# Rotary embedding in a fused attention and expert kernel: one full-width sine product, with its two partition halves exchanged by a transfer on SyncE's queue

**Trace summary.** The page is one execution under the profiler, slowest core; times in us unless marked ns, Lnnn a source line. Parts: engine busy times, 40 slices in busy tenths (PEclk is TensorE's granted clock), DMA queues, the critical chain, the costliest instruction groups (busy, mean ns, idle before and its releaser), DMA issues. The chain is left out here.

```text
span 2520.6 us, 46112 instructions
## 1 busy us (share of the span) xinstructions
PE 2287.5 (91%) x13826; PEld 1927.6 (76%) x13827; DVE 1639.8 (65%) x3713; ACT 1415.0 (56%) x3549; POOL 953.6 (38%) x953
## 2 busy tenths in 40 slices
PE   5999999999999999999999849799999999899997
PEld 4777777877777787777777748588878888777786
DVE  6777777777787787777777627533334444377666
ACT  4776776777676767767767623333345555423332
POOL 3443444344344444434434300566400000266563
PEclk9999999999999999999999969899999999999999
DMA  8300100010010011001000011544233333434552
GB/s 282 104 18 17 33 26 24 17 33 17 17 33 17 17 33 33 17 17 33 17 17 25 23 64 59 182 160 150 84 98 102 103 102 104 140 126 161 163 164 94
DMA packets 158372, 184.47 MB, mean 73 GB/s; under 512 B 14193, under 2 KB 143730, under 8 KB 158322
## 3 DMA queue, kind: packets, MB, share of 16 engines
q1 hardware_dynamic: 143730, 141.87, 17.5%
q0 software_dynamic: 14592, 41.96, 5.1%
HBM read 98.32 MB, written 85.46 MB: 73 GB/s over the span
## 5 line engine op out<-in xcount | busy, mean ns | idle before, releaser
L841 POOL TENSOR_TENSOR roped<-rope_c,rope_s 128x512 f32<-128x512 f32 x192 | 249.5, 1299 | 391.6 <-DVE rope_s L671 391.6
L960 PE MATMUL sh_h_ps<-sh_xT,shared_w_split 128*128 128x512 f32 x1536 | 387.5, 404 | 6.6 <-DVE sh_xT L1018 6.4
L846 POOL TENSOR_TENSOR kq<-roped,kq 128x512 fp32r<-128x512 f32 x192 | 247.4, 1289 | 319.2 <-ACT kq L461 319.2
L960 PEld LDWEIGHTS sh_h_ps<-sh_xT,shared_w_split 128*128 128x128 f32 x1536 | 291.4, 195 | 69.9 <-issue 6.8
L624 DVE TENSOR_TENSOR pT<-t_ps,pT 128x512 fp32r<-128x512 f32 (+3 forms) x512 | 232.1, 484 | 163.3 <-ACT pT L461 161.7
L312 PE MATMUL s_ps<-kq 128*128 128x512 f32 (+3 forms) x1536 | 327.3, 336 | 9.3 <-POOL kq L846 9.3
L477 ACT ACTIVATE probs<-probs,row_inv 128x512 f32<-128x512 f32 (+3 forms) x512 | 267.4, 562 | 92.6 <-DVE row_inv L638 92.6
L339 PEld LDWEIGHTS o_ps<-pT,v_split 128*128 128x128 f32 x1536 | 239.6, 190 | 88.3 <-DVE pT L624 23.4
L339 PE MATMUL o_ps<-pT,v_split 128*128 128x512 f32 (+3 forms) x1536 | 274.7, 328 | 31.5 <-DVE oT L624 15.6
L461 ACT ACTIVATE pT<-t_ps 128x512 fp32r<-128x512 f32 (+3 forms) x512 | 202.6, 436 | 135.2 <-PE t_ps L325 116.7
L468 ACT ACTIVATE probs<-s_ps,neg_max 128x512 f32<-128x512 f32 (+3 forms) x512 | 267.4, 530 | 10.9 <-DVE neg_max L630 9.5
(11 more groups left out here) (157 smaller groups left out, 3970.0 us busy)
## 6 DMA issues: line engine op xcount, KB each, us to landing
expert_rows<-filler SPq DMA_DIRECT2D x136, 128.0 KB, 1.9
e_x<-expert_rows SPq DMA_DIRECT2D x136, 128.0 KB, 2.0
expert_results<-e_y SPq DMA_DIRECT2D x136, 128.0 KB, 1.7
x_in<-_attn_hidden_states_dram SPq DMA_DIRECT2D x16, 512.0 KB, 4.0
x_res<-_attn_hidden_states_dram SPq DMA_DIRECT2D x16, 512.0 KB, 4.3
x<-yn SPq DMA_DIRECT2D x16, 512.0 KB, 3.2
xn<-wkv_in SPq DMA_DIRECT2D x16, 512.0 KB, 3.2
sh_x_in<-xn SPq DMA_DIRECT2D x16, 512.0 KB, 5.0
```

Source lines behind the costliest of these rows:

```text
L841: pool.tensor_tensor(roped[:, r, :], rope_c[:, r, :], rope_s[:, r, :], ALU.add).then_inc(rope_sum, 1)
L846: pool.tensor_tensor(kq[:, parity, j, LO, :], roped[:, r, :], kq[:, parity, j, HI, :].bitcast(F32), ALU.subtract).then_inc(kq_lo, 1)
L960: mm = pe.matmul(bank[:], w[:, a, k, m * P:(m + 1) * P], xT[:, c, k, :], start=(n == 0), stop=(n == 3 * KC - 1))
```

**Old kernel.**

| | before |
|---|---|
| time, median of 3 | 2526.81 us |
| the profiled execution: its own time / its span | 2522.28 us / 2520.6 us |
| granted TensorE clock, mean | 0.976 |
| PE, busy in the span | 2287.5 us, 91% |
| DVE, busy | 1639.8 us, 65% |
| ACT, busy | 1415.0 us, 56% |
| POOL, busy | 953.6 us, 38% |
| rope_c product (L663), 128 partitions | x192, median 691 ns |
| rope_s products (L670, L671), 64 partitions each | x192 each, medians 693 and 683 ns |
| GpSimd's sum roped (L841) | x192, median 1283 ns |

**Task.**

```python
def _rotate_half(x):
    x1, x2 = (x[..., :x.shape[-1] // 2], x[..., x.shape[-1] // 2:])
    return jnp.concatenate((-x2, x1), axis=-1)
...
q = q * cos + _rotate_half(q) * sin
k = k * cos + _rotate_half(k) * sin
...
attn = jnp.einsum('bhtd,bhsd->bhts', q, k) * scale
attn = jnp.where(causal, -jnp.inf, attn)
attn = jax.nn.softmax(attn, axis=-1)
out = jnp.einsum('bhts,bhsd->bhtd', attn, v)
```

**Change tried.** The sine product is taken at the full width of 128 partitions, the same partitions in and out, with a table whose sign is turned. Two transfers of 64 partitions each on SyncE's queue then write its upper half to the lower half of `rope_swapped` and its lower half to the upper; `rope_swapped` is the idle half of an input buffer. GpSimd's sum waits for the transfers too. On VectorE the sine product comes first and the cosine product right behind it, and the places of the products in VectorE's order change. SyncE's work is cut into steps, with the 136 stores of zeros spread over the four steps of the first block.

```diff
+        rope_swapped = wq_in[:, :, T:2 * T]
...
+            def swap_halves(pair, j, parity):
+                n = pair * 3 + j
+                r = (parity * 3 + j) % 2
+                half = D // 2
+                sp.wait_ge(sin_ready, n + 1)
+                sp.dma_start(rope_swapped[0:half, r, :], rope_s[half:D, r, :]).then_inc(swapped[r], 16)
+                sp.dma_start(rope_swapped[half:D, r, :], rope_s[0:half, r, :]).then_inc(swapped[r], 16)
...
             def work(b, first, last):
+                for p in range(NP):
+                    def swap_next(j):
+                        if not (last and p == NP - 1):
+                            swap_halves(b * NP + p + 1, j, (p + 1) % 2)
+                    if p == 0 and not last:
+                        sp.wait_ge(xn_ready, b + 1)
+                        sp.dma_start(x_in[:], rows_of(x_rows, b + 1)).then_inc(x_loaded, 16)
+                    swap_next(0)
+                    swap_next(1)
+                    if p == 2 and not first:
+                        sp.wait_ge(x1_ready, b)
+                        sp.dma_start(rows_of(x1_rows, b - 1), yn[:]).then_inc(x1_stored, 16)
+                    if p == 2:
+                        sp.dma_start(x_res[:], rows_of(x_rows, b)).then_inc(res_loaded, 16)
+                    swap_next(2)
+                    if first:
+                        sp.wait_ge(filler_ready, 1)
+                        for n in range(p * TILES // NP, (p + 1) * TILES // NP):
+                            sp.dma_start(xs[n * P:(n + 1) * P, :], filler[:]).then_inc(xs_filled, 16)
+                    if p == 3 and not first:
+                        sp.wait_ge(xn2_ready, b)
+                        sp.dma_start(rows_of(xn2_rows, b - 1), xn2_sb).then_inc(xn2_stored, 16)
...
-            def rotate_cos(pair, j, parity, unit, bank):
+            def rotate(pair, j, parity, unit, bank):
...
                 wait_if_any(dve, rope_sum, n - 1)
-                dve.tensor_tensor(rope_c[:, r, :], bank[:], tables[:, t, :], ALU.mult)
-
-            def rotate_sin(pair, j, parity, unit, bank):
...
-                dve.tensor_tensor(rope_s[0:half, r, :], bank[half:D], tables[0:half, t + 1, :], ALU.mult)
-                dve.tensor_tensor(rope_s[half:D, r, :], bank[0:half], tables[half:D, t + 1, :],
-                                  ALU.mult).then_inc(ring_free, 1)
...
+                dve.tensor_tensor(rope_s[:, r, :], bank[:], tables[:, t + 1, :], ALU.mult).then_inc(sin_ready, 1)
+                dve.tensor_tensor(rope_c[:, r, :], bank[:], tables[:, t, :], ALU.mult).then_inc(ring_free, 1)
...
                     row_max(b, p, 0)
                     if before:
                         pT_low(pb, pp, 3)
-                    rotate_next(0, rotate_cos)
+                    rotate_next(0)
                     row_max(b, p, 1)
                     inverse(b, p, 0)
                     if before:
                         pT_low(pb, pp, 4)
                     if p == 1 and not first:
                         y_statistics(b - 1)
-                    rotate_next(0, rotate_sin)
-                    rotate_next(1, rotate_cos)
                     inverse(b, p, 1)
                     if before:
                         oT_low(pb, pp, 0)
                     row_max(b, p, 2)
-                    rotate_next(1, rotate_sin)
+                    rotate_next(1)
...
                     row_max(b, p, 3)
-                    rotate_next(2, rotate_cos)
                     pT_low(b, p, 1)
-                    rotate_next(2, rotate_sin)
+                    rotate_next(2)
                     inverse(b, p, 3)
...
                 pool.wait_ge(ring_free, unit + 1)
+                pool.wait_ge(swapped[r], ((pair - parity) * 3 + (parity * 3 + j) // 2 * 2 + 2) * 16)
...
-                pool.tensor_tensor(roped[:, r, :], rope_c[:, r, :], rope_s[:, r, :], ALU.add).then_inc(rope_sum, 1)
+                pool.tensor_tensor(roped[:, r, :], rope_c[:, r, :], rope_swapped[:, r, :],
+                                   ALU.add).then_inc(rope_sum, 1)
...
-    sin = np.concatenate([-np.sin(angle), np.sin(angle)])
+    sin = np.concatenate([np.sin(angle), -np.sin(angle)])
```

More of the change, by code:

```diff
@@ L186, in attention_phase @@
         v_hi = sem("v_hi")
+        sin_ready = sem("sin_ready")
+        swapped = [sem("swapped0"), sem("swapped1")]
         rope_sum = sem("rope_sum")
@@ L237, in _ @@
             sp.dma_start(router_w[:], router_wT.rearrange("(k p) e -> p k e", p=P)).then_inc(consts_loaded, 16)
-            def work(b, first, last):
[L240 to L256, removed]
+            def swap_halves(pair, j, parity):
[5 more added lines that the diff above has]
+                sp.dma_start(rope_swapped[half:D, r, :], rope_s[0:half, r, :]).then_inc(swapped[r], 16)
@@ L258, in _ @@
+            for j in range(3):
+                swap_halves(0, j, 0)
             batches(sp, work)
@@ L662, in rotate_cos @@
                 wait_if_any(dve, rope_sum, n - 1)
-                dve.tensor_tensor(rope_c[:, r, :], bank[:], tables[:, t, :], ALU.mult)
-            def rotate_sin(pair, j, parity, unit, bank):
-                r = (parity * 3 + j) % 2
-                t = 0 if j == 0 else 2
-                half = D // 2
-                dve.tensor_tensor(rope_s[0:half, r, :], bank[half:D], tables[0:half, t + 1, :], ALU.mult)
-                dve.tensor_tensor(rope_s[half:D, r, :], bank[0:half], tables[half:D, t + 1, :],
-                                  ALU.mult).then_inc(ring_free, 1)
-            def rotate(*which):
-                rotate_cos(*which)
-                rotate_sin(*which)
+                dve.tensor_tensor(rope_s[:, r, :], bank[:], tables[:, t + 1, :], ALU.mult).then_inc(sin_ready, 1)
+                dve.tensor_tensor(rope_c[:, r, :], bank[:], tables[:, t, :], ALU.mult).then_inc(ring_free, 1)
             def v_low(b, i):
@@ L737, in work, with rotate_next @@
                     pb, pp = (b, p - 1) if p else (b - 1, NP - 1)
-                    def rotate_next(j, part=rotate):
+                    def rotate_next(j):
                         if more:
-                            part(b * NP + p + 1, j, (p + 1) % 2, *ring_unit(b, RING_ROPE[p] + j))
+                            rotate(b * NP + p + 1, j, (p + 1) % 2, *ring_unit(b, RING_ROPE[p] + j))
                     def v_next(i):
```

**After the run.** New time over old: 1.0396, so slower.

| | before | after |
|---|---|---|
| time, median | 2526.8 us (2518.0 to 2527.0) | 2624.4 us (2622.9 to 2625.3) |
| ratio after / before | | 1.0396, 95% interval 1.0376 to 1.0417 |
| profiled execution: time / span | 2522.28 / 2520.6 us | 2622.88 / 2621.2 us |
| granted TensorE clock, mean | 0.976 | 0.966 |
| first residual sum of the attention phase starts at | 164.06 us | 207.10 us |

A forecast was written before the change was run, and what follows sets the result against it. The prediction took TensorE to bound the attention phase. Its terms gave 2527 - 5 + 77 + 32 + 15 = 2646 us, taken as 2640 us because some waits overlap, range 2575 to 2710 us.

The forecast's parts named there:

- TensorE sets the pace: Attention phase: TensorE is the bounding engine, busy 187.44 of 200 us, against VectorE 155.06 and ScalarE 140.29.
- The lost product: VectorE, attention phase: 0.68 us less in each of 192 places, 131 us of busy time, credited as 5 us gain.
- Head 1's sum comes 2 us late: Attention steps: late sum delays ScalarE's kq_high by 2 us; 1.2 us reaches TensorE, 64 times, costing 77 us.
- Head 0's products ahead of the second row maximum: VectorE's order: both products delay pT's last low part, which the values await; 64 times 0.5 us, 32 us.
- The stores of zeros hold the queue in the first block: SyncE's queue: 34 stores a step delay the next exchange about 5 us in each of four steps; 15 us cost.
- The strongest way to the other side: Idle ScalarE absorbs head 1's late sum, VectorE feeds norms and pT sooner: 2500 us; chance of faster 0.08.

**Why the prediction was right on the time, and where its terms were not.**

The forecast was 2640 us, slower; measured were 2624.4 us. The main cause of the slowdown is the transfers: with the same order and products but no transfers, so that the halves are not exchanged, the kernel took 2491.8 us, so they cost about 132 us. Most of that comes from one head of three. With head 1's products moved ahead of a low part and a row maximum on VectorE, transfers and all, the kernel took 2526.3 us against 2606.1 us without that move (both with the stores of zeros spread out), 80 us. Some of the 80 us may be the move's own, as the new order of the products cost 23 us without any transfer (2491.8 against 2468.7); that part was not isolated.

- **TensorE sets the pace.** Right. From 300 to 500 us its busy time fell from 187.44 to 179.19 us, and the period of a block rose from 89.43 to 93.56 us, mostly by idle time of TensorE: from 300 to 1400 us it was busy 1027.87 us before and 989.13 after, which is 83.6 and 84.1 us a block.
- **The lost product frees 131 us of VectorE and is worth 5 us, as TensorE hardly waits for it.** This step failed. Without the second half-width product, in the old order and with no exchange, the kernel took 2468.7 us against 2521.9: 53 us. TensorE did wait for VectorE: from 300 to 1400 us the trace of the kernel before has 29.0 us of waits for the low parts of xnT and oT and for a PSUM buffer, and with one product less all three are gone, 2.4 of the 3.24 us that a block gained. ScalarE's wait for reciprocals fell as well, from 72.0 to 22.1 us in 1100 us, but TensorE's wait for the low parts of pT behind it rose, from 29.8 to 33.3 us; what made the rest of the gain stays open. VectorE's own saving was also larger than 131 us, 158 us of busy time: a half-width product held the engine for 0.71 us from start to start, the full-width one 0.60. In the new order without transfers 30 us of gain remain (2491.8 against 2522.1).
- **Head 1's sum comes 2 us late, 1.2 us a step reach TensorE, 77 us.** The mechanism is right, and the size too as far as the move of head 1 measures it. The sum starts 3.06 us behind the end of the sine product (forecast 2.7). The transfer landed in 2.3 us where 1.9 were taken; the 0.3 us for hand-overs, which no row gave, came out as 0.03 us ahead of the first issue and some 0.2 behind the landing. ScalarE stands idle for it 2.33 us in an exchange of a later block, and moving the head gave 4.75 us a block, 1.19 us a step, 80 us in all. The time reached TensorE by late low parts, and by the PSUM buffer of head 2, whose products stand behind them on VectorE: 28.7 us of waits for that buffer in 1100 us, against 4.0 before, and none with head 1 moved.
- **Head 0's products ahead of the second row maximum, 0.5 us a step, 32 us.** The mechanism is right, the size was three times too large: with the cosine product put back behind the low part the time fell by 10 us, 0.15 us a step. One product took 0.60 us from start to start (777.04 to 777.64), not 0.7, and the wait of VectorE ahead of the low part, 0.37 to 0.44 us before the change, absorbed most of it. The slack ends there: with the three products a head of the kernel before in the new places the values waited 60.7 us in 1100 us instead of 7.0, and the kernel took 2635.5 us.
- **The stores of zeros hold the queue in the first block, 15 us.** The mechanism is right, the size was too small: 34 issues of 18.2 us in all kept a transfer from 61.65 to 69.72 us, 8 us and not 5. Spreading them over all blocks brought the first residual sum of the attention phase forward by 28.9 us (207.10 to 178.20) and the time down by 18 us; a part of the difference is that the spread stores lengthen the later blocks by 0.29 us each.
- **Not in the forecast.** About 35 us of the transfers' cost remain with head 1 moved and the stores spread out (2526.3 against 2491.8). Some 11 us of them lie ahead of the first residual sum (170.44 against 159.74 us) and 21 us in the 14 blocks behind it (periods of 89.10 and 87.58 us). Head 2's exchange delays the second scores of one step in each block, by up to 1.4 us, 10.0 us in 1100 us or half of these 21 us. What makes the other half was not isolated.
- **The strongest way to the other side, ScalarE takes up the late sum and the kernel comes to 2500 us.** It didn't happen. ScalarE waited 106.9 us of 1100 for the sums, against 27.5 before the change, and the delay went on to VectorE and TensorE. 2491.8 us is what the kernel takes when there is no exchange at all.

That the total was met is in part luck, because misses cancel: the gain was put 48 us too low (5 for 53), while the costs came to about 155 us (132 of transfers, 23 of order) for the 124 us forecast.

The Trainium skill, "DMA: Bandwidth & Descriptors" (Rules for kernel authors), says that a DMA should be issued early and waited for late, so that its fixed cost overlaps with other work. The run with head 1 earlier agrees: the same transfers, started ahead of a low part and a row maximum, left ScalarE no wait in the exchange looked at (the sum was done at 735.98 us and ScalarE came to it at 737.72), and the kernel took 80 us less.

**What to carry to other kernels.**

Price a transfer that replaces arithmetic by its time from end of product to start of use, 3 us here, and look at each consumer for an engine in fixed order that arrives before that; a place a few instructions earlier in the producer's order was worth 80 us where the whole change cost 98. Time taken off an engine that is not the bottleneck can still pay (53 us for 158) when the bottleneck waits for its results: add up these waits over a whole block, here 2.4 us for VectorE's low parts and buffers, before you put the gain at nothing. And keep bulk issues out of a queue that carries a transfer somebody waits for.

**What the runs showed of the hardware.**

- VectorE's product of 64 partitions by 512 from PSUM shows 683 to 693 ns, that of 128 partitions 691 ns: half the partitions save nothing.
- The 64-partition product that reads one half of the partitions and writes the other held VectorE longer than the full-width one, though their rows show the same: 0.71 us from its start to the next instruction's (747.29, 748.00, 748.71), against 0.60 for the 128-partition product. Whether the half width or the change of partitions does it, no run separates.
- Two 128-partition products back to back on VectorE start 0.60 us apart (777.04, 777.64) while each shows 0.68 us, so a row's duration can be more than what the instruction adds to the time.
- An exchange of halves within the on-chip memory, two transfers of 128 KB, takes 3.06 us from the end of the product to the start of the sum: 0.03 us to the first issue, 0.51 us to the second, and 2.52 us from there to the sum (2.3 us to landing, median).
